# Router of a mixture of experts inside an attention stage: the mask made one turn earlier, the norm's root made by VectorE alone

**Trace summary.** The page is one execution under the profiler, slowest core; times in us unless marked ns, Lnnn a source line. Parts: engine busy times, 40 slices in busy tenths (PEclk is TensorE's granted clock), DMA queues, the critical chain, the costliest instruction groups (busy, mean ns, idle before and its releaser), DMA issues. The chain is left out here.

```text
span 2118.6 us, 36268 instructions
## 1 busy us (share of the span) xinstructions
PE 1985.5 (94%) x10882; PEld 1695.8 (80%) x10882; DVE 1523.5 (72%) x4585; ACT 1310.6 (62%) x3164; POOL 472.8 (22%) x767
## 2 busy tenths in 40 slices
PE   6899999999999899999799999999999998999992
PEld 5799899889889677887678888888888886677761
DVE  4587887887787498877548787787787784555554
ACT  3676777777776487888348777787676773222220
POOL 0000000000000277766002212213223122233331
PEclk9999999999999899999899999999999999999996
DMA  4454144144230310010417555555455441899995
GB/s 170 167 207 182 45 188 182 58 175 182 73 143 1 115 56 23 23 57 4 134 66 192 159 143 138 154 155 154 131 154 159 114 117 36 261 316 317 313 289 167
DMA packets 131635, 302.89 MB, mean 143 GB/s; under 512 B 19466, under 2 KB 77194, under 8 KB 122634
## 3 DMA queue, kind: packets, MB, share of 16 engines
q1 hardware_dynamic: 105626, 208.67, 29.8%
q0 software_dynamic: 25840, 92.15, 15.7%
HBM read 208.77 MB, written 91.97 MB: 142 GB/s over the span
## 5 line engine op out<-in xcount | busy, mean ns | idle before, releaser
L877 DVE TENSOR_TENSOR l_e_lo<-l_T,l_e_hi 128x512 fp32r<-128x512 f32 (+3 forms) x624 | 369.2, 619 | 235.0 <-ACT l_e_hi L1013 234.7
L1013 ACT ACTIVATE l_e_hi<-l_T 128x512 fp32r<-128x512 f32 (+1 forms) x624 | 317.6, 582 | 298.4 <-PE l_T L710 298.3
L710 PE MATMUL l_T<-ident,l_E 128*128 128x128 f32 (+1 forms) x2496 | 300.7, 269 | 6.7 <-DVE l_e_lo L877 6.3
L1005 ACT ACTIVATE l_E<-l_E,l_negm 128x512 f32<-128x512 f32 (+1 forms) x416 | 298.2, 729 | 9.8 <-DVE l_negm L861 9.7
L710 PEld LDWEIGHTS l_T<-ident,l_E 128*128 128x128 f32 (+1 forms) x2496 | 274.5, 140 | 23.8 <-issue 14.0
L690 PE MATMUL l_S<-l_ctxT_hi,l_q_hi 128*128 128x512 f32 (+3 forms) x624 | 262.7, 421 | 6.0 <-DVE l_mx L855 3.3
L737 PE MATMUL l_O<-l_e_hi,l_ctxN_hi 128*128 128x384 f32 (+1 forms) x704 | 254.8, 362 | 2.7 <-DVE xnT L904 2.7
L739 PE MATMUL l_O<-l_e_hi,l_ctxN_lo 128*128 128x384 f32 (+1 forms) x704 | 244.9, 348 | 0.0
L738 PE MATMUL l_O<-l_e_lo,l_ctxN_hi 128*128 128x384 f32 (+1 forms) x704 | 244.9, 348 | 0.0
L1605 ACT ACTIVATE s_sq<-s_ps 128x512 f32<-128x512 f32 (+1 forms) x364 | 215.5, 598 | 40.8 <-PE s_ps L1518 15.5
L692 PE MATMUL l_S<-l_ctxT_hi,l_q_lo 128*128 128x512 f32 (+3 forms) x624 | 237.4, 380 | 0.0
(11 more groups left out here) (298 smaller groups left out, 4092.7 us busy)
## 6 DMA issues: line engine op xcount, KB each, us to landing
token_rows<-zero SPq DMA_DIRECT2D x56, 1024.0 KB
ex_wgu<-in_wgu SPq DMA_DIRECT2D x101, 352.0 KB, 4.2
ex_wd<-in_wd SPq DMA_DIRECT2D x101, 192.0 KB, 5.4
l_side<-r_rows POOLq DMA_DIRECT2D x32, 564.1 KB, 4.4
ex_rows<-token_rows SPq DMA_DIRECT2D x101, 128.5 KB, 5.8
l_ctxT_raw<-in_ctxT SPq DMA_DIRECT2D x16, 722.0 KB, 7.1
l_ctxN_raw<-in_ctxN SPq DMA_DIRECT2D x16, 704.0 KB
l_q_raw<-q_rows SPq DMA_DIRECT2D x42, 192.0 KB, 5.0
```

Source lines behind the costliest of these rows:

```text
L710: ins = pe.transpose(T_ps[c][0:w, 128 * j:128 * j + rows], E[0:rows, buffer_of(b, t), lo:lo + w], ident[0:rows, 0:rows])
L877: dve.tensor_tensor(e_lo[:, TB * c:TB * c + n, at:at + rows], T_ps[c][:, 0:128 * n].rearrange("p (j q) -> p j q", j=n)[:, :, 0:rows], e_hi ...
L1005: act.activation(E[0:rows, buffer_of(b, t), lo:lo + w], said, ACT.Exp, bias=negm[0:rows, t:t + 1], accum_out=den[0:rows, kk, c:c + 1]).the ...
L1013: act.activation(e_hi[:, TB * c:TB * (c + 1), at:at + rows], T_ps[c][:, :].rearrange("p (j q) -> p j q", j=TB)[:, :, 0:rows], ACT.Copy).th ...
```

**Timings so far.**

- median of three runs: 2122.11 us
- the profiled execution, its span: 2120.39 us, 2118.6 us
- TensorE busy (share): 1985.5 us (94%)
- VectorE busy: 1523.5 us (72%)
- ScalarE busy: 1310.6 us (62%)
- 1100 to 1600 us, inside layer 1's attention: TensorE, VectorE, ScalarE busy: 479.48, 399.06, 367.75 us
- ScalarE's table loads at L1005 (exponential), 1000 to 1700 us: 7, 9.0 us
- ScalarE's table loads at L1307 (root), whole execution: 8, 1283 ns each

**Reference program.**

```python
def _layernorm(x, axis=-1, eps=1e-05):
    m = jnp.mean(x, axis=axis, keepdims=True)
    v = jnp.var(x, axis=axis, keepdims=True)
    return (x - m) / jnp.sqrt(v + eps)
...
x = x + _L1_xattn_ref(_layernorm(x), ctx_1024, ...)      # the attention stage of layer 1
x = x + _L1_ffn_ref(_layernorm(x), ...)                  # routed rows: this norm
...
logits = jnp.einsum('th,eh->te', x, gate_w)
scores = jax.nn.softmax(logits, axis=-1)
topk_w, topk_ids = jax.lax.top_k(scores, TOP_K)          # TOP_K = 6
topk_w = topk_w / (jnp.sum(topk_w, axis=-1, keepdims=True) + EPS)
```

**Change tried.** Step 17, the mask, follows chunk 2 of turn 27, right behind step 16, and no longer chunk 0 of turn 28. The ranks' product stays in turn 28. For the norm, ScalarE's square root, VectorE's reciprocal of it and one Newton step (five VectorE operations in steps 3 to 7) become an integer shift and an integer-constant guess and three Newton steps of three operations each (eleven operations in steps 3 to 6), all on VectorE. Step 8, which norms the rows, follows chunk 1 of turn 23, no longer chunk 2.

```diff
-              (23, 1): (7,), (23, 2): (8,), (24, 0): (9,), (25, 2): (10,), ...
-              (27, 0): (14,), (27, 1): (15,), (27, 2): (16,), (28, 0): (17,), (28, 2): (18,), (29, 0): (19,),
+              (23, 1): (8,), (24, 0): (9,), (25, 2): (10,), ...
+              (27, 0): (14,), (27, 1): (15,), (27, 2): (16, 17), (28, 2): (18,), (29, 0): (19,),
...
-    ACT_AT = {21: 0, 24: 1, 25: 2, 26: 3}
-    CHAIN = 21
+    ACT_AT = {24: 1, 25: 2, 26: 3}
+    CHAIN = 27
...
         elif s == 3:
-            dve.wait_ge(self.root_s, b + 1)
-            dve.reciprocal(rstd, root).then_inc(chain, 1)
-        elif s == 4:
+            dve.wait_ge(self.var_s, b + 1)
+            dve.tensor_scalar(rstd.bitcast(I32), var.bitcast(I32), 1, None, ALU.arith_shift_right).then_inc(chain, 1)
             after(1)
-            dve.tensor_tensor(t, rstd, rstd, ALU.mult).then_inc(chain, 1)
-        elif s == 5:
-            after(2)
-            dve.wait_ge(self.var_s, b + 1)
-            dve.tensor_tensor(t, t, var, ALU.mult).then_inc(chain, 1)
-        elif s == 6:
-            after(3)
+            dve.tensor_scalar(rstd.bitcast(I32), rstd.bitcast(I32), -1.0, float(0x5f3759df), ALU.mult, ALU.add).then_inc(chain, 1)
+        elif s < 7:
+            n = 3 * (s - 4) + 2
+            after(n)
+            dve.scalar_tensor_tensor(out=t, in0=rstd, scalar=var, in1=rstd, op0=ALU.mult, op1=ALU.mult).then_inc(chain, 1)
+            after(n + 1)
             dve.tensor_scalar(t, t, -0.5, 1.5, ALU.mult, ALU.add).then_inc(chain, 1)
-        elif s == 7:
-            after(4)
+            after(n + 2)
             dve.tensor_tensor(rstd, rstd, t, ALU.mult).then_inc(chain, 1)
...
     def act_step(self, act, b, s, ps, copies=None):
-        if s == 0:
-            act.wait_ge(self.var_s, b + 1)
-            act.activation(self.col[0:Q, 1:2], self.col[0:Q, 0:1], ACT.Sqrt).then_inc(self.root_s, 1)
-        elif s == 1:
+        if s == 1:
...
-                routing.act_step(act, LAST, 0, None)
...
-                for s in range(10):
+                for s in (*range(7), 8, 9):
                     routing.dve_step(dve, LAST, s, None, None, copies)
```

More of the change, by code:

```diff
@@ L1125, in __init__ @@
         self.made, self.whole_made, self.gate_s, self.chain = sem("made"), sem("whole"), sem("gate"), sem("chain")
-        self.stats_s, self.aggr_s, self.var_s, self.root_s, self.xn_s, self.ids_s = (
-            sem(n) for n in ("stats", "aggr", "var", "root", "xn", "ids"))
+        self.stats_s, self.aggr_s, self.var_s, self.xn_s, self.ids_s = (sem(n) for n in ("stats", "aggr", "var", "xn", "ids"))
         self.turned, self.taken, self.copied, self.logits, self.neg_s, self.exp_s = (
@@ L1160, in dve_step @@
         col, chain = self.col[0:Q, :], self.chain
-        var, root, rstd, t, neg, Z, tot = (col[:, i:i + 1] for i in range(7))
+        var, rstd, t, neg, Z, tot = (col[:, i:i + 1] for i in (0, 2, 3, 4, 5, 6))
         p, mask, key, top, chosen = (v[0:Q, :] for v in (self.p, self.mask, self.key, self.top, self.chosen))
@@ L1178, in dve_step @@
         elif s == 3:
-            dve.wait_ge(self.root_s, b + 1)
-            dve.reciprocal(rstd, root).then_inc(chain, 1)
-        elif s == 4:
+            dve.wait_ge(self.var_s, b + 1)
+            dve.tensor_scalar(rstd.bitcast(I32), var.bitcast(I32), 1, None, ALU.arith_shift_right).then_inc(chain, 1)
             after(1)
-            dve.tensor_tensor(t, rstd, rstd, ALU.mult).then_inc(chain, 1)
-        elif s == 5:
-            after(2)
-            dve.wait_ge(self.var_s, b + 1)
-            dve.tensor_tensor(t, t, var, ALU.mult).then_inc(chain, 1)
-        elif s == 6:
-            after(3)
+            dve.tensor_scalar(rstd.bitcast(I32), rstd.bitcast(I32), -1.0, float(0x5f3759df), ALU.mult, ALU.add).then_inc(chain, 1)
[4 more added lines that the diff above has]
+            after(n + 1)
             dve.tensor_scalar(t, t, -0.5, 1.5, ALU.mult, ALU.add).then_inc(chain, 1)
-        elif s == 7:
-            after(4)
+            after(n + 2)
             dve.tensor_tensor(rstd, rstd, t, ALU.mult).then_inc(chain, 1)
         elif s == 8:
-            after(5)
+            after(11)
             if b == 0:
@@ L1211, in dve_step @@
         elif s == 12:
-            after(6)
+            after(12)
             dve.tensor_scalar(p, p, Z, None, ALU.mult).then_inc(chain, 1)
         elif s == 13:
-            after(7)
+            after(13)
             dve.max(top, p).then_inc(chain, 1)
         elif s == 14:
-            after(8)
+            after(14)
             dve.tensor_reduce(tot, top[:, 0:TOPK], AX_X, ALU.add).then_inc(chain, 1)
         elif s == 15:
-            after(9)
+            after(15)
             dve.memset(top[:, TOPK:8], -2.0).then_inc(chain, 1)
         elif s == 16:
-            after(10)
+            after(16)
             dve.match_replace(key, top, p, -1.0).then_inc(chain, 1)
         elif s == 17:
-            after(11)
+            after(17)
             dve.tensor_scalar(mask, key, 0.0, None, ALU.is_lt).then_inc(self.mask_s, 1)
@@ L1237, in dve_step @@
         elif s == 20:
-            after(12)
+            after(18)
             dve.max(chosen, key).then_inc(chain, 1)
         elif s == 21:
-            after(13)
+            after(19)
             dve.tensor_scalar(self.place[0:Q, b, :], chosen[:, 0:TOPK], -1.0, float(FAR), ALU.mult, ALU.add)\
@@ L1252, in dve_step @@
         elif s == 23:
-            after(9)
+            after(15)
             dve.tensor_scalar(tot, tot, 1e-20, None, ALU.add).then_inc(chain, 1)
         elif s == 24:
-            after(14)
+            after(20)
             dve.reciprocal(tot, tot).then_inc(chain, 1)
@@ L1259, in dve_step @@
             i = s - 25
-            after(15 + i)
+            after(21 + i)
             if i == 0:
@@ L1265, in dve_step @@
         else:
-            after(21)
+            after(27)
             dve.tensor_scalar(self.weight[0:Q, b, :], self.weight[0:Q, b, :], tot, None, ALU.mult).then_inc(self.weighed, 1)
```

**Predicted.** TensorE was taken to bound layer 1's attention stage, busy 479.48 of 500 us. 2122.1 - 4.2 - 0.5 + 0.5 gave about 2117.9, stated as 2117.8 us, 8 times in 10 between 2113.5 and 2122.5.

**Effect.** The edit hardly moved the run time (-0.22%).

The changed kernel takes 2117.89 us (median of 20 runs) against 2122.95 us of 20 runs of the kernel before: a ratio of 0.9978 (0.9969 to 0.9987). That is 5.1 us less by the medians, and 2.8 to 6.6 us by the interval. A second set of runs gave 0.9979 (0.9964 to 0.9993), 3.3 us less by the medians. The profiled execution took 2114.37 us with a span of 2112.5 us.

A forecast was written before the change was run, and what follows sets the result against it.

The forecast's parts named there:

- Only part of the wait comes back: At the ranks' product, turn 27's low parts also hold TensorE; 0.6 of 1.6 us returns per block, 4.2 us in seven.
- ScalarE's relief is worth 0.5 us: In seven blocks the root, table load and reload leave ScalarE, 2.8 us each; it mostly waits, so 0.5 us in all.
- Six more VectorE operations per block are absorbed: Turns 22 and 23: some 1.2 us more VectorE work per block, mostly hidden in idle time; nothing, or 0.5 us lost.
- The last block's norm is 0.5 us longer: On the path into the experts' stage: 0.5 us longer, partly paid back by one table load fewer before the first silu.
- The strongest way to be slower: Added operations delay turns 22 and 23's maxima and low parts, TensorE waits 1.2 us per block: 2126.5 us; slower: chance 0.08.

**Why the prediction was right, and where it missed.**

**The measured outcome and its main cause.** The kernel became 0.22% faster, 5.1 us by the medians, because TensorE waits less for the router's mask. In the block turn where it forms the ranks, TensorE stood idle 1.6 us until VectorE had made the mask behind a softmax chunk; now it stands 0.9 us, until the low parts of the turn before are done. With only the mask moved the kernel took 2118.11 us against 2121.01 (the interval of the ratio, 0.9971 to 1.0001, just reaches no change); with only the norm changed it took 2126.50 us. With the mask moved the other way, by one chunk, it took 2137.96 us. The new norm, in contrast, is a small loss by the traces; its interval, 0.9996 to 1.0032, holds no change.

Each run's time can be split in two, since it has a mean granted clock: (1 - clock) x span is the most that it can have lost by half clock, and the rest holds what the order of work costs. It is the most and not the loss, as half clock costs nothing where TensorE has no work: in the profile before, 17.0 of 47.1 us of it fall behind TensorE's last product. Within a kernel, runs with 1 us more of it took 0.75 us longer. The kernels ran in two sets, each beside the kernel before; the first row of the changed kernel is of a set by itself. Means over all runs of each kernel, in us:

```
kernel                             runs   mean time   clock    at most      rest
before (first set)                  30     2122.0     0.9766      49.6     2072.4
before (second set)                 23     2121.7     0.9772      48.4     2073.3
mask alone                          12     2117.6     0.9765      49.7     2067.9
norm alone                          12     2125.6     0.9760      51.0     2074.6
changed                             20     2118.4     0.9771      48.5     2069.9
changed (second set)                12     2117.7     0.9775      47.6     2070.1
changed, ScalarE's root kept        10     2118.1     0.9766      49.5     2068.6
changed, old norm in last block     11     2117.6     0.9777      47.1     2070.5
mask one chunk later                 5     2136.4     0.9718      60.2     2076.2
```

In the rest, moving the mask is worth 4.5 us, the norm costs 2.2 us, and both together give 3.2 us (second set: 2073.3 - 2070.1). The clock gives another 0.8 us in that set at most. The standard error of these differences is 0.6 to 1.0 us, so no number here is better than that.

**The forecast, 2117.8 us within 2113.5 to 2122.5, held.** That it lies 0.1 us from the median is luck: it started from 2122.1 us, and 20 runs of the kernel before gave 2122.95, and several of its steps were off. Its steps:

- *Only part of the wait comes back, since the low parts of the turn before also hold TensorE; 0.6 us per block, 4.2 us in seven.* The mechanism was right, and the sizes were off in ways that nearly cancel. The wait fell from 1.64 to 0.90 us in the first block, and the two turns together from 9.81 + 4.21 to 8.97 + 4.34 us, so 0.71 us per block. The forecast had counted 0.25 us from the release to TensorE's start, as behind the mask; behind the low part it was 0.07 us. But it counted seven blocks, and the seventh block's product falls into the drain, where nothing came back: from the last maximum to the last statistics took 29.6 us before and 30.0 to 30.1 us after (TensorE had waited only 0.4 us for that block's mask: 10.1 us for all seven, 9.7 for the first six; it now waits 0.9 us there, for the low parts). Six times 0.71 less 0.4 is 3.9 us.
- *ScalarE's relief is worth 0.5 us.* It was worth nothing. With the root and its table loads put back, 2.8 us of ScalarE per block, every turn in which the router works kept its length to 0.05 us, but for those with half clock behind the ranks' product. ScalarE waits there for TensorE's transposes: that idle time rose from 298.3 to 315.8 us over the execution. The Trainium skill, page "ScalarE: Activation LUTs", section on table sets, tells to keep exponentials and square roots apart since each has its own table set; the trace agrees on the loads, 1283 ns each, but here they hid in idle time.
- *Six more VectorE operations per block are absorbed: nothing, or a loss of 0.5 us.* Most was absorbed, but not all: 0.13 us per block was left, 0.9 us in seven. The forecast counted over 1 us of VectorE's idle time ahead of the low parts of each turn. That is so where the norm is made (1.44 us), but a turn later, where TensorE transposes the normed rows, it is 0.18 us. VectorE came into that turn late and used it up, and TensorE's transposes, which follow the low parts, began at 2.25 us into the turn in place of 2.10.
- *The last block's norm is 0.5 us longer, partly paid back by a table load fewer.* This step failed in two ways. Its own terms, eleven operations of 0.20 us less five of them and 0.6 us of waiting, give 0.6 us and not 0.5. The wait for the rows grew by 0.7 us, from 1.5 to 2.2, and nothing was paid back: the first silu comes earlier (1.4 us behind the statistics, not 2.8), but the path runs through the rows. And the longer idle stretch was followed by half clock in all four profiles with the new norm there, and in none of the four with the old one. The start of the experts' stage took 1.4 us longer (39.4 to 40.8 us). With the old norm in this block alone it was 39.4 us again.
- *The granted clock was left out.* In the two traces it makes the larger part of the difference at the end of the attention stage: the extra lengths of the products' turns sum to 1.5 + 3.1 + 1.5 = 6.1 us before and 1.5 us after. That this is mostly the luck of two executions is shown by the means: what the clock can have cost fell by some 1 us from before to changed. Whoever compares two traces by their spans alone would take this for the effect of the change.
- *The strongest way to be slower, to 2126.5 us (its terms give 2126.3): the added operations delay turns 22 and 23 by 1.2 us, and TensorE waits for that.* VectorE's maxima came 0.72 us later for two turns; TensorE's own work in these turns kept its distances to 0.03 us, and 0.13 us was left a turn later.

Added up: 3.9 - 0.9 - 1.4 = 1.6 us from the turns and the start of the experts' stage. The rests say 3.2 us and the clock at most 0.8; the medians say 5.1 us, with 2.8 as the lower bound. So 1.2 to 3.5 us of the gain have no named place. Some of it can be the clock in the attention stage, which the 1.6 us leave out. From execution to execution the stages ahead of layer 1's attention take 1111.0 to 1115.7 us in these profiles, and the experts' tiles 259.5 to 263.6 us, so the profiles are too far apart to place the rest, and it stays open.

**What to carry to other kernels.**

When a wait is moved away, look for the second-latest condition of the same instruction: here the low parts cap the gain at 0.7 of 1.6 us. Work taken from an engine that mostly waits for the bottleneck is worth nothing, and if it is rewritten for another engine it costs that engine's longer path wherever too little idle time hides it: here in the last block, and in the one turn whose idle time is 0.18 us and not 1.44. Look for the turn with the least, not for the usual one. To price a change of 0.2%, compare turn lengths between traces and not spans, by the starts of the bottleneck's own work, and set beside them the mean granted clock of many runs.

**What was not expected of the hardware.**

An idle stretch of TensorE of 0.9 to 2.3 us, in a stage where it is otherwise nearly always busy, can be followed by half clock, and the longer stretch more often. Behind the ranks' product, in the six turns of each profile:

```
idle ahead of the product   profiles   products   followed by half clock   cost each
0.9 us                          5         30                8              1.5 us
1.6 us                          2         12                7              1.5 (4), 3.1 us (3)
2.3 us                          1          6                6              3.1 us (6)
```

Putting 0.7 us more on each of seven waits cost 14.4 us by the means: 10.6 us go with the clock (60.2 - 49.6 by the split above, an upper bound), as the mean granted clock over the runs fell from 0.9766 to 0.9718, and 3.8 us are the rest. In the other direction, from 1.6 to 0.9 us, the means show nothing: 49.7 us with the mask alone, against 49.6.

The counts of the table make the other direction look larger than it is, some 5 us per execution (2.4 against 7.7). Each profile is one execution, and these were not average ones. The five profiled executions with 0.9 us had a mean granted clock of 0.979, where all runs of their kernels have 0.977, which is some 3 us less by the clock; the two with 1.6 us had 0.975, where all runs have 0.976 to 0.977, some 3 us more. Why 0.7 us more of idle time costs 10.6 us by the clock, and 0.7 us less gives nothing back, stays open.
